# A language-model tower: one-hot embedding turned so that tokens lie on partitions, in one-pass products with split tables

### Which function is being tuned?

```python
# embedding: a table of 250 moves and a table of PP ratios, through one linear layer
ratio = min(pp / max(pp, 1), 1.0)          # used and maximal PP are the same input
enc   = relu(move_table[tokens])           # 128 features
pp    = pp_table[floor(31 * (1 - ratio))]  # 32 features
h = concat(enc, pp) @ W.T + b
# four blocks, each on the layer norm of h
h = h + phasor_attention(layernorm(h))     # gelu/tanh encoders, sin and cos, causal sum
h = h + moe(layernorm(h))                  # 8 experts of 64-256-64, top 2
h = h + linear_attention_tower(layernorm(h))  # 4 layers with feed-forward
h = h + moe_relu(layernorm(h))             # 8 experts of 64-256-64, top 2
```

### What was edited?

The embedding's products are turned around: the one-hot rows are the stationary operand and the table the moving one, so that tokens come out on partitions and no transpose is needed. Both are read as F32R, a one-pass format. The table is kept as two halves side by side, its upper part as rounded to F32R by ScalarE and the remainder by VectorE (`table_split`), and VectorE adds the two halves of the result while it writes `H` (`embedded`). The copies to `HT`, the transposes, the copies to `H` on ScalarE and two memsets go away. The product that spreads the PP numbers now stands ahead of the embedding's products, GpSimd makes `iota_f` ahead of its transfer of `pp_i`, VectorE's order of compares, table steps and constants is another (`wave_constants` comes after the moments of the embedding), and `WARM_EMB` is 5 instead of 3.

```diff
@@ -62,7 +62,7 @@
 
 
 WARM_START, WARM_EMB, WARM_TURNS, WARM_WAVES, WARM_EXPERTS, WARM_AGAIN, WARM_LAYERS, WARM_SECOND, WARM_LAST = (
-    4, 3, 1, 1, 3, 9, 4, 3, 1)
+    4, 5, 1, 1, 3, 9, 4, 3, 1)
 
 
 A_ENC1, A_ENC2, A_V, A_O, A_VEC = 0, 2 * P, 4 * P, 5 * P, 6 * P
@@ -127,8 +127,7 @@
             early[:, 0:VOCAB], early[:, VOCAB:VOCAB + D], early[0:PPROWS, VOCAB + D:VOCAB + D + S],
             early[0:PPROWS, VOCAB + D + S:VOCAB + 2 * D + S], early[0:1, VOCAB + 2 * D + S:])
         ppR = sb("ppR", [PPROWS, PPROWS])
-        tab = sb("tab", [P, 3, D])
-        HT = sb("HT", [P, W])
+        tab = sb("tab", [P, 3, 2, D])
 
         wa0 = sb("wa0", [P, A_COLS])
         rows0 = sb("rows0", [P, 2 * D + 2 * E])
@@ -212,12 +211,10 @@
         w1_split = [sem(f"w1_split{m}") for m in range(2)]
         moves_ready, steps_ready, tab_made, hot_ready = (
             sem("moves_ready"), sem("steps_ready"), sem("tab_made"), sem("hot_ready"))
-        unit_ready, tok_f_ready, pp_f_ready, tok_spread, pp_spread, tab_read = (
+        unit_ready, tok_f_ready, pp_f_ready, tok_spread, pp_spread, tab_read, tab_split = (
             sem("unit_ready"), sem("tok_f_ready"), sem("pp_f_ready"), sem("tok_spread"), sem("pp_spread"),
-            sem("tab_read"))
-        pad_ready = sem("pad_ready")
-        embt_made, ht_ready, emb_made, emb_kept = (
-            [sem(f"{name}{j}") for j in range(NJ)] for name in ("embt_made", "ht_ready", "emb_made", "emb_kept"))
+            sem("tab_read"), sem("tab_split"))
+        emb_made, emb_kept = ([sem(f"{name}{j}") for j in range(NJ)] for name in ("emb_made", "emb_kept"))
 
         moments = [sem(f"moments{j}") for j in range(NJ)]
         centred = [sem(f"centred{j}") for j in range(NJ)]
@@ -297,11 +294,9 @@
             PS[:, 2, :], PS[0:PPROWS, 3, :], [PS[:, b, 0:D] for b in (5, 0, 1)], PS[:, 4, 0:W],
             PS[:, 6, 0:E * HC].rearrange("p (c e) -> p c e", c=HC))
 
-        def embt_ps(j):
-            return PS[:, (4, 6)[j], 0:P]
-
         def emb_ps(j):
-            return PS[:, 2 + j, 0:P]
+
+            return PS[:, (4, 6)[j], 0:NS * 2 * D].rearrange("p (s h d) -> p s h d", s=NS, h=2)
 
         b1_rows_ps = PS[0:E, 6, 0:HID]
 
@@ -404,13 +399,14 @@
         def _(pool):
             gp = nc.gpsimd
             step = Chain(pool, pool_step)
+            step(gp.iota(iota_i[:, :], [[0, 1]], base=0, channel_multiplier=1))
+            step.settle()
+            gp.tensor_copy(iota_f[:, 0:1], iota_i[:, :]).then_inc(iota_ready, 1)
             pool.dma_start(pp_i[:, :], a["itok"].unsqueeze(0)).then_inc(step_in, 16)
-            step(gp.iota(iota_i[:, :], [[0, 1]], base=0, channel_multiplier=1))
             step(gp.iota(epos_i[:, :], [[P, NJ], [0, NS]], base=1, channel_multiplier=1))
             step(gp.iota(which_u[:, :], [[0, NG], [1, E]], base=0, channel_multiplier=0))
             step(gp.memset(ident[:, :], 0.0))
             step.settle()
-            gp.tensor_copy(iota_f[:, 0:1], iota_i[:, :]).then_inc(iota_ready, 1)
             gp.affine_select(out=ident[:, :], in_=ident[:, :], compare_op=ALU.not_equal, fill=1.0, base=0,
                              pattern=[[-1, P]], channel_multiplier=1).then_inc(ident_ready, 1)
             step(gp.memset(power[:, :], -0.5))
@@ -506,15 +502,8 @@
 
             for k, rows in enumerate((P, VOCAB2, PPROWS)):
                 act.wait_ge(tab_made, k + 1)
-                ac.copy(tab[0:rows, k, :], tab_ps[k][0:rows, :]).then_inc(tab_read, 1)
-
-            for j in range(NJ):
-                act.wait_ge(embt_made[j], 1)
-                ac.copy(tile(HT, j), embt_ps(j)).then_inc(ht_ready[j], 1)
-
-            for j in range(NJ):
-                act.wait_ge(centred[j], 1)
-                ac.copy(tile(H, j), emb_ps(j)).then_inc(emb_kept[j], 1)
+                ac.copy(tab[0:rows, k, 0, :].bitcast(F32R), tab_ps[k][0:rows, :]).then_inc(tab_read, 1)
+
             turned_out(LN_EMB)
 
             def upper(experts):
@@ -664,8 +653,6 @@
             step.settle()
             step(ve.tensor_tensor(iota_f[:, 2:3], iota_f[:, 2:3], iota_f[:, 3:4], ALU.add))
 
-            ve.memset(tab[:, 2, :], 0.0).then_inc(pad_ready, 1)
-            ve.memset(hot[:, 2, :], 0.0).then_inc(pad_ready, 1)
             step(ve.tensor_scalar(turn[:, 1:2], p_, 64.0, -64.0, ALU.is_ge, ALU.mult))
             step.settle()
             step(ve.tensor_tensor(turn[:, 2:3], p_, turn[:, 1:2], ALU.add))
@@ -675,22 +662,15 @@
                 rows = (P, VOCAB2, PPROWS)[k]
                 src = pp_ps if k == 2 else tok_ps[0:rows, :]
                 key = (p_, iota_f[0:VOCAB2, 1:2], iota_f[0:PPROWS, 2:3])[k]
-                ve.tensor_scalar(part(hot[0:rows, k, :], j), part(src, j), key, None,
+                ve.tensor_scalar(part(hot[0:rows, k, :], j).bitcast(F32R), part(src, j), key, None,
                                  ALU.is_le if k == 2 else ALU.is_equal).then_inc(hot_ready, 1)
 
-            dve.wait_ge(tok_spread, 1)
-            for j in range(NJ):
-                for k in range(2):
-                    one_hot(k, j)
-            ppT = pp_steps
-            dve.wait_ge(steps_in, 16)
-            ve.tensor_copy(ppR[:, 0:1], ppT[:, 0:1]).then_inc(steps_ready, 1)
-            ve.tensor_tensor(ppR[:, 1:9], ppT[:, 31:249:31], ppT[:, 0:218:31], ALU.subtract).then_inc(steps_ready, 1)
-            ve.tensor_tensor(ppR[:, 9:10], ppT[:, 255:256], ppT[:, 248:249], ALU.subtract).then_inc(steps_ready, 1)
-            dve.wait_ge(pp_spread, 1)
-            dve.wait_ge(pad_ready, 2)
-            for j in range(NJ):
-                one_hot(2, j)
+            def table_split(k):
+
+                rows = (P, VOCAB2, PPROWS)[k]
+                dve.wait_ge(tab_read, k + 1)
+                ve.tensor_tensor(tab[0:rows, k, 1, :].bitcast(F32R), tab_ps[k][0:rows, :], tab[0:rows, k, 0, :],
+                                 ALU.subtract).then_inc(tab_split, 1)
 
             step.settle()
             step(ve.tensor_scalar(turn[:, 4:5], turn[:, 2:3], 16.0, 0.5, ALU.is_ge, ALU.mult))
@@ -700,13 +680,39 @@
             step(ve.tensor_tensor(turn[:, 7:8], turn[:, 4:5], turn[:, 5:6], ALU.add))
             step.settle()
             step(ve.scalar_tensor_tensor(turn[:, 0:1], turn[:, 6:7], 0.5, turn[:, 7:8], ALU.add, ALU.add))
-            step.settle()
-            step(ve.tensor_scalar(turn[:, 4:5], turn[:, 0:1], -TWO_PI, None, ALU.mult))
-            step(ve.tensor_scalar(turn[:, 5:6], turn[:, 3:4], TWO_PI, None, ALU.mult))
-            step(ve.reciprocal(turn[:, 6:7], turn[:, 0:1]))
-            step.settle()
-            step(ve.tensor_tensor(turn[:, 1:2], turn[:, 3:4], turn[:, 6:7], ALU.mult))
-            step(ve.tensor_scalar(turn[:, 2:3], turn[:, 6:7], ROUND, None, ALU.mult))
+
+            dve.wait_ge(tok_spread, 1)
+            one_hot(0, 0)
+            one_hot(1, 0)
+            table_split(0)
+            ppT = pp_steps
+            dve.wait_ge(steps_in, 16)
+            ve.tensor_copy(ppR[:, 0:1], ppT[:, 0:1]).then_inc(steps_ready, 1)
+            ve.tensor_tensor(ppR[:, 1:9], ppT[:, 31:249:31], ppT[:, 0:218:31], ALU.subtract).then_inc(steps_ready, 1)
+            ve.tensor_tensor(ppR[:, 9:10], ppT[:, 255:256], ppT[:, 248:249], ALU.subtract).then_inc(steps_ready, 1)
+            table_split(1)
+            one_hot(0, 1)
+            one_hot(1, 1)
+            table_split(2)
+            dve.wait_ge(pp_spread, 1)
+            for j in range(NJ):
+                one_hot(2, j)
+
+            def embedded(j):
+
+                dve.wait_ge(emb_made[j], 1)
+                ve.tensor_reduce(cols(tile(H, j)), emb_ps(j).rearrange("p s h d -> p s d h"), AX_X,
+                                 ALU.add).then_inc(emb_kept[j], 1)
+
+            def wave_constants():
+
+                step.settle()
+                step(ve.tensor_scalar(turn[:, 4:5], turn[:, 0:1], -TWO_PI, None, ALU.mult))
+                step(ve.tensor_scalar(turn[:, 5:6], turn[:, 3:4], TWO_PI, None, ALU.mult))
+                step(ve.reciprocal(turn[:, 6:7], turn[:, 0:1]))
+                step.settle()
+                step(ve.tensor_tensor(turn[:, 1:2], turn[:, 3:4], turn[:, 6:7], ALU.mult))
+                step(ve.tensor_scalar(turn[:, 2:3], turn[:, 6:7], ROUND, None, ALU.mult))
 
             def measure(n, srcs, guard, made, count, before=None, between=None):
 
@@ -797,7 +803,10 @@
                                             ALU.mult).then_inc(ratio_ready, 1)
 
 
-            measure(LN_EMB, [emb_ps(j) for j in range(NJ)], EPS, emb_made, 1)
+            for j in range(NJ):
+                embedded(j)
+            measure(LN_EMB, [tile(H, j) for j in range(NJ)], EPS, emb_kept, 1)
+            wave_constants()
             for j in range(NJ):
                 norm(LN_EMB, j, Xn, normed[j])
             turned_out(LN_EMB)
@@ -1042,35 +1051,35 @@
             te.matmul(tab_ps[0][:, :], moves[:, 0:P], move_w, start=True, stop=True).then_inc(tab_made, 1)
```

(24 more changed lines are left out.)

### What does the profiler show before the change?

How to read it: one execution, slowest core, us unless ns; L and a number is a source line. 1 busy time by engine, 2 the same in 40 slices (tenths; PEclk the granted TensorE clock), 3 DMA queues, 4 the chain that set the end, 5 groups by cost and what they waited for, 6 DMA issues and landing times.

```text
span 129.6 us, 2282 instructions; the slowest of 8 cores (128.5 to 129.6 us)
## 1 busy us (share of the span) xinstructions
PE 118.9 (92%) x744; PEld 83.6 (64%) x744; DVE 84.8 (65%) x351; ACT 73.1 (56%) x155; POOL 34.7 (27%) x62
## 2 busy tenths in 40 slices
PE   5799999999999999997999899889997999999992
PEld 1472857558657756775777686668676857657751
DVE  3875496787961466878657866876697586351461
ACT  5303499668999932753635281548145525959610
POOL 6975500472029306403300422040304040000000
PEclk9999999999999999999999999999999999999999
DMA  2989998800000000000000000000000000000001
GB/s 65 187 223 287 301 311 293 329 25 0 0 3 0 5 0 0 3 0 5 0 0 0 0 0 0 5 0 0 3 0 5 0 0 0 0 0 3 5 0 40
DMA packets 2254, 6.80 MB, mean 52 GB/s; under 512 B 673, under 2 KB 1089, under 8 KB 1730
## 3 DMA queue, kind: packets, MB, share of 16 engines
q1 hardware_dynamic: 2208, 6.65, 17.3%
q0 software_dynamic: 32, 0.00, 0.0%
q10 hardware_dynamic: 2, 0.00, 0.0%
HBM read 6.52 MB, written 0.13 MB: 51 GB/s over the span
## 4 chain that ended last, share of the span: by engine, by line
PE 68%; DVE 18%; issue 5%; DMA 3%; ACT 3%; POOL 1%; ACTq 0%; DVEq 0%; POOLq 0%
PE PS L1197 12%; PE PS L1209 9%; PE PS L1374 4%; PE PS L1078 4%; DVE mom L718 4%; PE PS L1367 3%; DMA pp_i<-in_itok 3%; PE PS L1115 3%; PE PS L1032 3%; PE PS L1051 2%; PE PS L1307 2%; PE PS L1330 2%; DVE var L732 2%; DVE Xn L753 2%; DVE Cen L733 2%
## 5 line engine op out<-in xcount | busy, mean ns | idle before, releaser
L447 POOL TENSOR_TENSOR rt<-var,power 128x2 f32<-128x2 f32 x28 | 19.1, 695 | 60.4 <-DVE var L732 43.4
L562 ACT ACTIVATE Hd<-PS,moev 128x512 f32<-128x512 f32 x32 | 19.9, 696 | 4.4 <-PE PS L1197 4.1
L1209 PE MATMUL PS<-Hd,w2m 128*64 128x256 f32 x128 | 16.2, 388 | 0.1
L1032 PE MATMUL PS<-warm 128*128 128x512 bf16 x40 | 12.9, 430 | 1.5 <-DVE warm L653 1.5
L1197 PE MATMUL PS<-SA,w1h 128*128 128x512 f32 x32 | 13.3, 416 | 0.0
L904 DVE SCALAR_TENSOR_TENSOR Tmp<-PS,moev,Wb 128x256 f32<-128x256 f32 x12 | 5.8, 484 | 11.2 <-PE PS L1209 8.5
L1197 PE MATMUL PS<-SA,w1l 128*128 128x512 f32 x32 | 12.7, 395 | 0.0
L1209 PEld LDWEIGHTS PS<-Hd,w2m 128*64 128x64 f32 x128 | 8.5, 136 | 5.7 <-ACT Hd L562 1.7
L718 DVE BATCH_NORM_STATS2 mom<-PS 128x6 f32<-128x128 f32 x24 | 7.1, 295 | 7.2 <-PE PS L1374 4.1
L493 ACT COPY XT<-PS 128x128 f32<-128x128 f32 x9 | 2.4, 265 | 11.6 <-PE PS L1078 11.6
L1078 PE MATMUL PS<-ident,Xn 128*128 128x128 f32 x20 | 6.5, 327 | 2.4 <-DVE Xn L753 2.0
(11 more groups left out here) (231 smaller groups left out, 257.5 us busy)
## 6 DMA issues: line engine op xcount, KB each, us to landing
w1r<-in_w1e SPq DMA_DIRECT2D x2, 1024.0 KB, 13.0
w2m<-in_w2e SPq DMA_DIRECT2D x2, 512.0 KB, 13.6
bd<-in_bd SPq DMA_DIRECT2D x1, 1024.0 KB, 12.2
f<-in_f SPq DMA_DIRECT2D x1, 1024.0 KB, 14.4
wa<-in_wa SPq DMA_DIRECT2D x1, 386.5 KB, 5.0
f<-in_f SPq DMA_DIRECT2D x1, 256.0 KB, 14.9
rows<-in_rows SPq DMA_DIRECT2D x1, 256.0 KB, 15.2
early<-in_early SPq DMA_DIRECT2D x1, 157.0 KB, 2.5
```

Source lines behind the costliest of these rows:

```text
L447: gp.tensor_tensor(rt[:, slot, c], var[:, slot, c], power[:, c], ALU.pow).then_inc(done[j], 1)
L562: ac.activation(Hd[:, i % HBUFS, c, :], up_bank(e, c), ACT.Gelu if m == 0 else ACT.Relu, bias=b1a[:, m, e, c:c + 1]).then_inc(up_read, 1)
L1032: te.matmul(where, warm[:, 0:P], warm[:, :], start=True, stop=True)
L1209: ins = te.matmul(down_slot(e)[s * D:(s + 1) * D, :], w2m[m][:, e, c * D:(c + 1) * D], Hd[:, i % HBUFS, c, s * S:(s + 1) * S], start=(c == ...
```

### How fast was the old version?

| | |
|---|---|
| median of 3 runs | 131.51 us (130.89 to 132.06) |
| the profiled execution's own time | 131.46 us |
| span of the slowest core in the profile | 129.6 us (the eight: 128.5 to 129.6) |
| TensorE matmul busy | 118.9 us, 92% |
| VectorE busy | 84.8 us, 65% |
| ScalarE busy | 73.1 us, 56% |
| chain that ended last, by engine | PE 68%, DVE 18%, issue 5%, DMA 3%, ACT 3%, POOL 1% |

### What was predicted before the run?

A chain of small steps, mostly TensorE's, was taken to bound the kernel. The root gains 0.9 us, but the first normalization's added waits leave about 0.5 us: 131.5 - 0.5 = 131.0 us, range 129.9 to 132.1 us.

### Faster or slower?

Run time went up by 1.1%.

The changed kernel takes 132.98 us in the median (132.45 to 133.16 us, 11 runs) against 131.61 us for the kernel before it in the same comparison. The ratio is 1.011, 95% interval 1.0086 to 1.0133: slower by about 1.4 us.

The account below looks back on a forecast made before the run.

Parts of the forecast that it names:

- the transfer's delay and what it reaches: Opening transfer of pp_i, now behind an iota and a copy: about 0.4 us later, landing near 5.5 us.
- the products of one pass: Embedding on TensorE: several passes' products removed (1.91 us in their last stretch); VectorE's last compares end near 8.8 us.
- its gain of 0.9 us: End of the embedding: the first reciprocal root can start near 10.3 us instead of 11.22 us.
- the reductions: Two added VectorE reductions of 128x256 ahead of the moments: 0.43 us each, ending near 9.65 us.
- the constants: Wave constants, 0.54 us, now after the moments; first normalization waits for them and second tile's moments, starting near 11.6 us.
- The rival named in the prediction: TensorE longer at half clock, encoder products and next stage: about 3 us, giving 134.0 us; slower by over 1%: 0.12.

### Why was the prediction wrong?

131.0 us was forecast, 0.5 us faster, in a range of 129.9 to 132.1 us; 132.98 us was measured, 1.4 us slower than before.

**The main cause** is GpSimd's order. The iota and its copy now stand ahead of the transfer of the PP numbers, which is issued at 1.43 us instead of 1.29 us, but lands 1.24 us later: ScalarE can start its copy pp_f at a median of 5.62 us instead of 4.38 us. With that order alone put back in the changed kernel, it took 131.96 us against 131.46 us for the kernel before, a loss of 0.50 us instead of 1.37 us; with the new order alone put into the kernel before, 132.16 us against 131.46 us, though there the interval of the ratio, 1.0000 to 1.0101, reaches down to no change. So some 0.7 to 0.9 us of the loss hang on two small instructions. In the four profiled executions with the new order, the other transfers left where they were, the copy started at a median of 5.5 to 5.6 us; in the three with the old order, at 4.4 to 4.8 us.

**Step that failed: the transfer's delay and what it reaches.** The prediction counted the transfer about 0.4 us later and landed at 5.5 us. The landing time was nearly right by luck, as the sum of a wrong start and a wrong delay: it was worked out from core 2, where it had been late already (pp_f at 5.06 us), while six of the eight cores had had it by 4.40 us. There it wasn't on the chain, since TensorE's own products led, but on four of the six it had next to no slack: their first embedding product started 0.77 to 0.79 us behind pp_f, as on the two late cores, at 5.09 to 5.19 us, and 5.09 us was the soonest on any core. So a landing at 5.6 us is some 1.2 us of new waiting there. That 0.14 us of later issue turn into 1.2 us points to contention: with the encoder weights and all later transfers issued from 3.25 us on instead of 1.70 us, and GpSimd's new order kept, pp_f started at a median of 4.16 us and the kernel took 131.88 us beside 131.91 us for the kernel before, in a single run. Half of the cores were still at 4.58 to 5.42 us, so what else it meets is open. VectorE, which runs its constants while the transfer is being made, is not the cause: held back until 3.25 us, it left pp_f at 5.47 us and the kernel at 132.71 us.

**Step that failed: the products of one pass.** The prediction let the embedding end with VectorE's last compare, near 8.8 us, as if the products were nearly free. On core 0, where the transfer came soonest, VectorE did end that compare at 9.02 us (8.17 us and 0.85 us), but TensorE ended its last product at 10.27 us. Here is that stretch, VectorE's and TensorE's rows of core 0 after the change:

```profile
8.17 0.85 DVE L665 TENSOR_SCALAR hot<-PS,iota_f 32x256 fp32r<-32x256 f32 x2
9.88 0.85 DVE L704 TENSOR_REDUCE H<-PS 128x128 f32<-128x256 f32 x2 [0.86 <-PE PS L1064]
```

```profile
7.69 2.40 PEld L1064 LDWEIGHTS PS<-tab,hot 122*128 122x128 f32 x10 [0.17 <-issue]
7.69 2.58 PE L1064 MATMUL PS<-tab,hot 122*128 122x128 f32 x10
```

The weight loads run without a gap beside the products, one per 0.24 us, and VectorE waits 0.86 us for them. Turning the product around has made the 128-column one-hot rows the stationary operand in the place of a 64-column table. With half as many columns streaming, a product still took 0.24 us, and before the change records with 64 columns loaded and 128 streamed, two to a product, had stood 0.12 us apart. So the columns streamed don't set the pace, and the load most likely does. Eight products took 2.10 us up to the first reduction where eight of two records each had taken 1.91 us. The products ended at a median of 9.52 us before and 9.43 us with GpSimd's order put back. On the cores where the transfer leads, the first root (GpSimd's reciprocal root for the layer norm) started 6.16 us behind pp_f before the change and 5.95 us behind it with the order put back, so the new embedding gains 0.2 us there; the prediction had 4.8 us in the place of the 5.95 us, from 5.5 to 10.3 us, and its gain of 0.9 us was never there. The Trainium skill, "TensorE: Matmul & The Clock Gate", section "LDWEIGHTS (loading the stationary operand)", says that a load's time goes by the columns of the stationary operand and not by the contraction. By its figure 128 columns would take about 0.11 us, an estimate. The trace agrees on the first: on core 0 the loads of 128, 122 and 32 rows took 322, 322 and 318 ns in the mean, all with 128 columns, and those with 64 columns before the change 218 ns. But it shows 0.24 us from load to load, about twice the figure, and the measurement decides.

**Step that held: the reductions, and in kind the constants.** The two reductions took 0.85 us together, where 0.86 us was put. The moments of both tiles and the constants, which now stand ahead of the first normalization, moved it from 0.83 us to 1.08 us behind the start of the first root. That is 0.25 us, about half of what was forecast, a root at 10.3 us and a normalization near 11.6 us. But moving the constants back into VectorE's idle time, with GpSimd's order put back too, took the distance to 0.83 us and left the kernel at 132.37 us against 131.91 us: it gained nothing that the measurement resolves. With the order alone put back the embedding's gain is spent by then: the first normalization started at a median of 11.46 us, against 11.38 us before.

**The rival named in the prediction, that TensorE stays at half its clock for longer, came true in part.** From the start of the first to the start of the second encoder stage the median of eight cores is 1.38 us before, 1.80 us after, and still 1.83 us with GpSimd's order put back. Two cores of the same execution after the change, core 5 and core 6, show the two rates:

```profile
14.19 1.13 PE L1108 MATMUL PS<-XT,wa 128*128 128x128 f32 x8
```

```profile
14.63 2.05 PE L1108 MATMUL PS<-XT,wa 128*128 128x128 f32 x8
```

The granted clock that the profile prints is 1.00 in both kernels for these stretches, so the level has to be read from the spacing of like records. The warm products of 512 columns, products of constants that only keep TensorE busy, show both levels. On core 5 after the change:

```profile
10.84 2.31 PE L1041 MATMUL PS<-warm 128*128 128x512 bf16 x5
```

Four took 1.89 us at 1.52 us and five take 2.31 us here, 0.42 us for one more: the 1.2 GHz level. Further on, between 27 and 30 us, two take 0.60 us and three 0.82 us on the same core, 0.22 us for one more: the 2.4 GHz level. The five right behind the embedding took 2.31 us on all eight cores, and the three before the change 1.49 us on all eight, both 0.42 us for one more, as with the four ahead of it. So TensorE was at the lower level on both sides of the embedding in both kernels, and the 0.24 us a product is most likely a figure of that level. Before the encoder stage TensorE had its embedding products and five warm products instead of three, then an idle gap. The 0.4 us that the encoder stage takes longer are about the size of the 0.5 us that stay when the order is put back: there the first encoder stage started at a median of 12.72 us against 12.66 us before, and the second at 14.54 us against 14.11 us. The kernel before with the new GpSimd order, and so with the old embedding at the late time, had 1.44 us here, which points to the embedding rather than to the lateness; but the changed kernel with the weights' transfers held back, with the same embedding and the same warm products, had 1.50 us, so the sign isn't clean. Each of these medians is from one execution. Whether it is the products, the number of warm products, the gap or chance wasn't tried, and stays open, and with it the cause of the last 0.5 us. The prediction's 3 us for it was far too much.

### What carries over to other kernels?

Before anything is put ahead of a small transfer, look at whether big transfers are issued right behind it, and look on every core: on one core it may be the first link of the chain, while on others it is off the chain by next to nothing. A product of one pass is not cheap for that: here, with 128 columns loaded as weights and 64 or 128 streamed, the streamed columns made no difference, and turning the stationary operand from 64 to 128 columns ate what the passes saved. And a transpose saved is to be weighed against the pass over PSUM that replaces it, here 0.85 us of VectorE against 0.43 us of TensorE on the chain and a copy.

### What did the runs show of the hardware?

A transfer of 2 KB issued from GpSimd 0.14 us later took a median of 4.2 us instead of 3.1 us from issue to landing (3.8 to 4.9 us over the cores, 2.2 to 3.8 us before), and 2.1 to 4.0 us with the weights' transfers held back.

VectorE's subtraction of 32x8 elements with two operands in SBUF took 0.15 us before, and between 0.90 and 1.08 us on five of the eight cores after, always ending near 7.57 us, when the first of GpSimd's two selections over 128x1024 elements ends (1.16 us each). Core 3, VectorE:

```profile
6.50 1.08 DVE L691 TENSOR_TENSOR ppR<-early 32x8 f32<-32x8 f32 x1
7.51 0.14 DVE L692 TENSOR_TENSOR ppR<-early 32x1 f32<-32x1 f32 x1
```

Core 5, GpSimd:

```profile
L433 POOL TENSOR_SCALAR_AFFINE_SELECT sel<-sel x2: 1162/1164/1167, 6.4 to 7.7; 128x1024 f32<-128x1024 f32 x2
```

The Trainium skill, "GPSIMD Engine Reference", section "1. Specifications", says that GpSimd shares its SBUF interfaces with VectorE and contends with instructions of two SBUF inputs; these rows agree. The late landing has pushed this instruction, which stands on the way to the PP table, into that stretch: on core 5 the products that need it start at 7.79 us behind a wait for it. On these five cores the embedding's last product ended at 10.90 us, 5.2 to 5.4 us behind pp_f, and on the other three 5.0 us behind it. So this wait is 0.2 to 0.4 us of what the order costs there; with the order put back the subtraction took 0.15 to 0.27 us on all cores.
